# Attention finish: one VectorE step per row tile, gamma and beta on GpSimd, other half-steps

### What is the reference?

```python
def reference(x, Wq, Wk, Wv, bias_table, gamma, beta, W_fc, W_proj):   # x: 8 x 1024 x 512
    xn = layernorm(x)
    # attention: 16 heads of 32
    attn = softmax(q @ k.T * E ** -0.5) + rel_bias
    out = attn @ v
    out = (out - mu) * rsqrt(var + LN_EPS) * gamma + beta      # over the 512 columns
    # feed-forward: squared relu, projection, five spiking steps
    g = silu(mean(spikes))
    return x + out * g
```

### What was edited?

VectorE's two operations on a finished tile, (row - mean) * gamma and then row * rstd + beta, become one tensor_scalar, (row - mean) * rstd. GpSimd multiplies by gamma and adds beta ahead of the gate, so it has four operations on a tile where it had two. VectorE's places move from half-steps 19 and 21 to 17 and 23, GpSimd's from steps 11 and 12 to 10 and 13. The semaphore counts follow. finish_last stays as it was.

```diff
--- before.py
+++ after.py
@@ -661,8 +661,8 @@
 SUM_VALUES, ROWS_1, ROWS_0, OUT_1, OUT_0 = 8, 10, 27, 28, 30
 LAST_OUT_1, LAST_OUT_0, LAST_STATISTICS, LAST_NORMALISE = 20, 23, {24: 0, 25: 1, 26: 2, 27: 3}, {29: 0, 30: 1, 31: 2}
 STATISTICS = {0: 0, 1: 1, 2: 2, 3: 3}
-NORMALISE = ({19: 0, 21: 1}, {19: 2, 21: 3})
-GATED = ({11: (0,), 12: (1,)}, {11: (2,), 12: (3,)})
+NORMALISE = ({17: 0, 23: 1}, {17: 2, 23: 3})
+GATED = ({10: (0,), 13: (1,)}, {10: (2,), 13: (3,)})
 
 CONSTS = 2 + TB - 1
 
@@ -748,7 +748,6 @@
         fin_log = sem("fin_log")
         fin_guess = sem("fin_guess")
         fin_newton = sem("fin_newton")
-        fin_centred = sem("fin_centred")
         fin_norm = sem("fin_norm")
         fin_loaded = [sem(f"fin_loaded{i}") for i in range(4)]
         fin_step = sem("fin_step")
@@ -870,12 +869,12 @@
 
             def load_tile(n):
 
-                wait(sp, fin_step, (n - 3) * 2)
+                wait(sp, fin_step, (n - 3) * 4)
                 for dst, name in ((gate_t, "gate"), (x_t, "x")):
                     sp.dma_start(dst[:, n % 4, :], tiles(name)[n]).then_inc(fin_loaded[n % 4], 16)
 
             def store_tile(F, t):
-                sp.wait_ge(fin_step, (F * 4 + t) * 2 + 2)
+                sp.wait_ge(fin_step, (F * 4 + t) * 4 + 4)
                 sp.dma_start(tiles("out")[F * 4 + t], tok[:, F % 3 * 4 + t, :]).then_inc(out_stored[F % 3], 16)
                 if F < 2 * NB - 1:
                     load_tile(F * 4 + t + 4)
@@ -1275,11 +1274,8 @@
                 if t == 0:
                     newton(F)
                 row = tok[:, F % 3 * 4 + t, :]
-                nc.vector.scalar_tensor_tensor(row, row, fmv[:, half, t, 0:1], spiking.gamma[:],
-                                               ALU.subtract, ALU.mult).then_inc(fin_centred, 1)
-                dve.wait_ge(fin_centred, F * 4 + t + 1)
-                nc.vector.scalar_tensor_tensor(row, row, frs[:, half, 6, t:t + 1], spiking.beta[:],
-                                               ALU.mult, ALU.add).then_inc(fin_norm, 1)
+                nc.vector.tensor_scalar(row, row, fmv[:, half, t, 0:1], frs[:, half, 6, t:t + 1],
+                                        ALU.subtract, ALU.mult).then_inc(fin_norm, 1)
                 if t == 3:
                     dve.wait_ge(fin_norm, F * 4 + 4)
 
@@ -1366,8 +1362,12 @@
                 row = tok[:, F % 3 * 4 + t, :]
                 pool.wait_ge(fin_norm, n + 1)
                 pool.wait_ge(fin_loaded[n % 4], (n // 4 + 1) * 32)
+                nc.gpsimd.tensor_tensor(row, row, spiking.gamma[:], ALU.mult).then_inc(fin_step, 1)
+                pool.wait_ge(fin_step, n * 4 + 1)
+                nc.gpsimd.tensor_tensor(row, row, spiking.beta[:], ALU.add).then_inc(fin_step, 1)
+                pool.wait_ge(fin_step, n * 4 + 2)
                 nc.gpsimd.tensor_tensor(row, row, gate_t[:, n % 4, :], ALU.mult).then_inc(fin_step, 1)
-                pool.wait_ge(fin_step, n * 2 + 1)
+                pool.wait_ge(fin_step, n * 4 + 3)
                 nc.gpsimd.tensor_tensor(row, row, x_t[:, n % 4, :], ALU.add).then_inc(fin_step, 1)
 
             def add_bias(b, hg, k):
```

### What did one profiled run look like?

The page is one execution under the profiler, slowest core; times in us unless marked ns, Lnnn a source line. Parts: engine busy times, 40 slices in busy tenths (PEclk is TensorE's granted clock), DMA queues, the critical chain, the costliest instruction groups (busy, mean ns, idle before and its releaser), DMA issues.

```text
span 3652.8 us, 55186 instructions
## 1 busy us (share of the span) xinstructions
PE 3476.2 (95%) x20204; PEld 1476.2 (40%) x20204; DVE 2439.2 (67%) x3950; ACT 2628.6 (72%) x3926; POOL 1584.5 (43%) x900
## 2 busy tenths in 40 slices
PE   3999999999999999899999999999999999999984
PEld 1444444444444444334343343343433433434331
DVE  5345544444444444777887887888888888788786
ACT  4233333333333333899999999999999999999994
POOL 1000000000000000367678677777786777777766
PEclk7999999999999999899999999999999999999997
DMA  4011111111111101313233232232232322233221
GB/s 175 30 42 42 65 42 42 42 42 42 50 61 55 42 30 38 91 47 99 65 92 106 76 105 76 84 115 67 85 105 77 98 82 86 89 94 86 77 76 64
DMA packets 143516, 262.99 MB, mean 72 GB/s; under 512 B 19312, under 2 KB 54896, under 8 KB 142736
## 3 DMA queue, kind: packets, MB, share of 16 engines
q1 hardware_dynamic: 143248, 259.47, 22.4%
HBM read 157.87 MB, written 59.83 MB: 60 GB/s over the span
## 4 chain that ended last, share of the span: by engine, by line
ACT 36%; issue 10%; PE 7%; DVE 5%; POOL 1%; DMA 1%; SPq 0%; ACTq 0%; DVEq 0%; POOLq 0%
ACT recurrence_or_probs L1116 19%; ACT s_sb L1123 17%; DVE s_sb L1190 2%; PE misc L990 2%; PE s_ps L1036 2%; PE acc L1067 2%; PE s_ps L1050 1%; DVE gate_or_tokens L1278 1%; POOL recurrence_or_probs L1383 1%; DVE nat L1226 0%; DMA xT<-xnT 0%; DVE outT L1209 0%; PE misc L972 0%; DVE frs L1268 0%; DVE gate_or_tokens L1281 0%
## 5 line engine op out<-in xcount | busy, mean ns | idle before, releaser
L1190 DVE TENSOR_SCALAR_CACHE_REDUCE s_sb<-s_ps 128x1024 f32<-128x1024 f32 x1024 | 1243.8, 1220 | 382.5 <-PE s_ps L1036 347.8
L1383 POOL TENSOR_TENSOR recurrence_or_probs<-recurrence_or_probs,toep 128x2048 f32<-128x2048 f32 (+3 forms) x384 | 1321.6, 3460 | 275.1 <-ACT recurrence_or_probs L1116 275.1
L1123 ACT ACTIVATE s_sb<-s_sb,nmax 128x1024 f32<-128x1024 f32 x1024 | 1194.9, 1167 | 12.6 <-DVE s_sb L1190 12.5
L1116 ACT ACTIVATE recurrence_or_probs<-s_ps 128x1024 f32<-128x1024 f32 x1024 | 1058.5, 1035 | 16.9 <-PE s_ps L1050 16.7
L463 PE MATMUL ps_fc<-xnT_part,w_fc 128*128 128x512 f16 x3072 | 707.2, 380 | 1.4 <-DVE xnT_part L602 1.4
L476 PE MATMUL ps_y<-w_pr,hid_part 128*128 128x512 f16 x3072 | 704.5, 379 | 0.0
L543 ACT ACTIVATE relu<-ps_fc 128x512 f32<-128x512 f32 x256 | 152.8, 597 | 745.2 <-PE ps_fc L463 745.2
L1036 PE MATMUL s_ps<-kst,qst 96*128 96x512 f16 x2048 | 616.6, 382 | 56.0 <-ACT recurrence_or_probs L1116 43.8
L610 DVE TENSOR_TENSOR hid<-relu 128x512 f32<-128x512 f32 x256 | 177.1, 692 | 715.9 <-ACT relu L543 715.9
L1050 PE MATMUL s_ps<-qst,kst 99*128 99x512 f16 x2048 | 615.6, 383 | 2.3 <-DMA qst<-sub_rows 0.7
L1418 POOL MEMSET unit<- 128x16 f32 x1 | 0.1, 111 | 1406.7 <-POOLq L350 1406.7
(11 more groups left out here) (130 smaller groups left out, 2382.0 us busy)
## 6 DMA issues: line engine op xcount, KB each, us to landing
toep<-table_rows SPq DMA_DIRECT2D x32, 2048.0 KB, 8.2
qst<-nat SPq DMA_DIRECT2D x384, 64.0 KB, 2.0
kst<-nat SPq DMA_DIRECT2D x384, 64.0 KB, 2.0
x_in<-in_x SPq DMA_DIRECT2D x16, 1024.0 KB, 7.3
xnT<-xnT_part SPq DMA_DIRECT2D x32, 512.0 KB, 3.8
gate<-gate_or_tokens SPq DMA_DIRECT2D x16, 1024.0 KB, 4.3
xT<-xnT SPq DMA_DIRECT2D x32, 512.0 KB, 9.9
x_or_gate<-gate SPq DMA_DIRECT2D x64, 256.0 KB, 2.8
```

The source lines that it names most:

```text
L1116: nc.scalar.activation(prob[:, k % PROBS, 2 * second:2 * second + 2, :].rearrange("p j n -> p (j n)"), s_ps[:, item_buffer(pair_item(m)), ...
L1123: nc.scalar.activation(s_sb[:, i % 4, :], s_sb[:, i % 4, :], ACT.Exp, bias=nmax[:, par, j, st:st + 1], scale=-1.0, accum_out=den[:, par, j ...
L1190: nc.vector.tensor_scalar(s_sb[:, i % 4, :], s_ps[:, item_buffer(tile_item(n)), :], -1.0, None, ALU.mult, ALU.min, accum_out=nmax[:, par, ...
L1383: nc.gpsimd.tensor_tensor(tile, tile, toep[:, par, :, at:at + width], ALU.add).then_inc(biased, 1)
```

### What were the times without the change?

| | before |
|---|---|
| median of 3 runs, us | 3652.63 (3652.52 to 3657.25) |
| the profiled execution, its own time, us | 3654.54 |
| its span, us | 3652.8 |
| busy, share of the span: TensorE | 95% |
| ScalarE | 72% |
| VectorE | 67% |
| GpSimd | 43% |

### What was expected?

ScalarE (529.01 of 531 us busy) and TensorE (520.21) were taken to set the pace in the attention. The sum was 3652.6 + 42 for the slots + 6 for the end = 3700 us, range 3662 to 3718.

### Faster or slower?

Change in run time: +1.0%.

| | before | after |
|---|---|---|
| median, us | 3652.57 (3650.96 to 3657.25, 4 runs) | 3690.83 (3689.28 to 3692.56, 4 runs) |
| the profiled execution, its own time, us | 3654.54 | 3690.25 |
| its span, us | 3652.8 | 3688.4 |

The kernel is slower by 1.03%: the ratio is 1.0103, 95% interval 1.0085 to 1.012. The change cost about 38 us.

The account below looks back on a forecast made before the run.

Parts of the forecast that it names:

- The main cause: Half-step 17 lies in GpSimd's run of bias additions; VectorE's new tensor_scalar there waits about 3.0 us until the addition ends.
- the VectorE work taken away gives nothing: In the attention, two VectorE operations of 0.75 us becoming one are not on the path, so removing them gives nothing.
- The length of the wait in a slot without Newton step: At half-step 17 VectorE stands about 3.0 us, works some 0.4; the row maximum ScalarE wants comes 1.4 us late.
- The slot with a Newton step: In half of the finishing slots, four short operations stand in front (some 0.8 us), making the row maximum 2.2 us late.
- The term of the slots as a whole: 14 slots of either kind lose 14 x 3.6 = 50 us, taken as 42 for the little slack of ScalarE and TensorE.
- Half-step 23 costs nothing: The second tile's VectorE operation at half-step 23 meets an idle GpSimd and adds no time.
- fall mostly into its idle stretch: GpSimd, busy 393.30 of 531 us, has room for its two added operations of about 1.27 us each.
- The end: GpSimd's last four tiles have four operations instead of two, 10 us more beside VectorE's last tiles; 6 us added.

### Why was the prediction right, and where its terms were off?

A slot of the attention has 32 half-steps; in the slots called finishing here it also finishes two row tiles of the batch before, and in every second of these four short operations, the Newton step, go in front of the first tile.

**The main cause: VectorE is held up at half-step 17 by GpSimd's bias addition. Right.** The prediction read from a 4-column tensor_scalar, which ended within 0.02 us of GpSimd's addition, that such an operation waits for GpSimd, and that half-step 17 lies in a run of additions. With the first tile alone put back from half-step 17 to 19 and everything else as changed, the kernel took 3659.2 us where the changed one takes 3690.8 and the old one 3652.6 to 3654.8: about 31 of the 38 us are this place. With the operation at half-step 17 replaced by a form with an accumulator (the product with rstd left out), which took 0.74 us while GpSimd was adding, the slots without a Newton step were as short as before the change (65.80 us against 65.78, and 66.82 with the change). The Trainium skill, page "SBUF — State Buffer", section "Who interferes with whom", has this as its one rule: VectorE and GpSimd share a second pair of ports, whoever starts first holds it for the whole instruction, a tensor_scalar in a two-port mode and an operation with two SBUF inputs want it, the form that writes out an accumulator doesn't. All three agree with these traces: the tensor_scalar stood 3.31 us, the operation with two inputs 3.63 with the old operations at the new places, the accumulator form 0.74.

**That the VectorE work taken away gives nothing: nearly right.** ScalarE and TensorE, not VectorE, set the pace in the attention; VectorE was busy 433 us of 531, ScalarE 529. But with the new operations at the old places ScalarE was 0.54 us earlier behind the second tile of each slot with a Newton step, so the shorter work did give something there.

**The length of the wait in a slot without Newton step: nearly right.** About 3.0 us of standing and 0.4 of work were said, and the operation took 3.31 with both. The row maximum that ScalarE wants then ended 6.8 us behind that of half-step 17 (2279.19 to 2286.03); 7.2 had been worked out. The loss was 1.1 us a slot instead of 1.4.

**The slot with a Newton step: mis-sized.** 2.2 us were forecast and 1.1 measured. The wait was taken from the other kind of slot. In these slots VectorE comes to half-step 17 later against GpSimd's run and stands 2.17 us there, not 3.0, so it lost 1.5 to 1.7 us. And 0.44 us of that came back: the old kernel's slots took 66.64 us with a Newton step and 65.78 without, and it lost this 0.44 to four operations of 0.75 us at the old places. Either half of the change gives it back (0.54 us with the new operations at the old places, 0.43 with the old operations at the new places).

**The term of the slots as a whole:** 42 us forecast, 32.3 measured in the trace. That 50 us had been cut to 42 rested on no row, and the two terms above were both too large; a missing one, the store below, went the other way.

**Half-step 23 costs nothing: right, as far as the sum shows.** With the second tile left at 23 and only the first put back, the finishing slots were 1.4 us longer in all.

**Left out: the store.** Once a batch VectorE waits for the store of the tile that GpSimd now finishes later (16.1 us in 7 times), of which 0.6 us a time reaches ScalarE, some 4 us. That the two operations GpSimd gains "fall mostly into its idle stretch" was too quick for that reason: it holds for GpSimd, not for those who wait for its results. With the new operations at the old places this wait is 3.3 us a time instead of 2.3 and the kernel took 3684.8 us, almost as slow as the whole change. In four of the seven slots with the wait TensorE's granted clock then fell to 0.50 for some 6.8 us; these took 70.0 to 70.1 us where the two with the clock at 1.00 took 67.1, and the kernel before 65.8.

**The end: the mechanism right, the number partly by luck.** 6 us were forecast, out of 10 us of added work of GpSimd and without a row for how much of it would show; 5.9 were measured. The by-form groups of the kernel after for VectorE's last four tiles (line, engine, operation, count, busy us, mean ns):

```profile
L1286 DVE SCALAR_TENSOR_TENSOR gate_or_tokens<-gate_or_tokens,fmv,gamma_row 128x512 f32<-128x512 f32 x4 | 5.1, 1266 | 0.0
L1289 DVE SCALAR_TENSOR_TENSOR gate_or_tokens<-gate_or_tokens,frs,beta_row 128x512 f32<-128x512 f32 x4 | 4.8, 1192 | 0.1
L1293 DVE TENSOR_TENSOR gate_or_tokens<-gate_or_tokens,x_or_gate 128x512 f32<-128x512 f32 x4 | 3.7, 928 | 0.1
L1295 DVE TENSOR_TENSOR gate_or_tokens<-gate_or_tokens,x_t 128x512 f32<-128x512 f32 x4 | 3.7, 926 | 0.1
```

They sum to 17.3 us where the same 16 operations took 11.6 before, 5.7 more: GpSimd's longer work now overlaps them, and they take turns with it (GpSimd's last operations took 1.59 us where they take 1.26 alone). The last Newton step and the operation before it stood behind GpSimd too, some 3 us in all, so something else at the end must have become shorter, which no run isolates. With the old operations at the new places the end was as short as before (76.3 us against 76.5), so it is the added operations that cost there.

### What carries over to other kernels?

When an operation of VectorE is moved, look what GpSimd runs at the new time. In these traces an operation of VectorE that reads two SBUF operands, or a plain tensor_scalar from SBUF to SBUF, stood until GpSimd's addition was over, however small it was itself (4 columns stood 2.17 us). An operation that reads its tile from PSUM did not: the row maximum took 1.22 us whether GpSimd was adding or not. What a held operation costs is the lateness of what stands behind it in VectorE's order. Work given to an engine with idle time is free only if nobody waits for its end: follow its result through the store to the next writer of the buffer.

### What was not expected of the hardware?

- A tensor_scalar of 128 x 512 f32 took 0.545 us in the median, but ended only 0.28 us behind GpSimd's addition when it had stood waiting. So the record of a held operation can't be split into a wait and the full duration. With two operands of 128 x 512 it ended 0.56 us behind (2292.97 against 2292.41) where it takes 0.75 alone.
- The Newton step's first operation reads the same 4 columns as both inputs and still stood 2.17 us, until 0.03 us behind GpSimd's addition.
- A stall of TensorE in which it was busy 1.95 us of four was followed by some 6.8 us at a granted clock of 0.50, with the new operations at the old places; in the kernel after TensorE was busy 2.89 us of the same four, and the clock stayed 1.00. The fall cost more than the stall: 2.9 us a slot against at most 1.3.
